# The quantised feed forward of the last layer: limits dropped, up's maxima regrouped, sigmoid ahead of the copies, the output stored in two parts

**Profile.** The page is one execution under the profiler, slowest core; times in us unless marked ns, Lnnn a source line. Parts: engine busy times, 40 slices in busy tenths (PEclk is TensorE's granted clock), DMA queues, the critical chain, the costliest instruction groups (busy, mean ns, idle before and its releaser), DMA issues.

```text
span 3097.8 us, 45959 instructions
## 1 busy us (share of the span) xinstructions
PE 2582.2 (83%) x18425; PEld 1875.7 (61%) x18425; DVE 1783.8 (58%) x4211; ACT 1041.5 (34%) x2389; POOL 517.6 (17%) x532
## 2 busy tenths in 40 slices
PE   6999898899999788886479959999964898986783
PEld 3666556544488677554368847878733777754542
DVE  4555434476511586738731136766577777769756
ACT  2333211133210133223411115554441556524344
POOL 3222200000031100002020023322201333311000
PEclk8989897899999787988689989999986999998786
DMA  3101000222120232000087621111002111100000
GB/s 120 27 22 27 8 27 1 87 68 71 59 74 28 76 116 70 1 3 0 2 343 259 241 80 55 55 47 47 29 0 103 56 61 63 48 31 3 4 0 14
DMA packets 46582, 187.83 MB, mean 61 GB/s; under 512 B 6401, under 2 KB 20129, under 8 KB 41761
## 3 DMA queue, kind: packets, MB, share of 16 engines
q1 hardware_dynamic: 44832, 180.70, 17.1%
q0 software_dynamic: 1536, 4.20, 0.4%
HBM read 174.61 MB, written 9.18 MB: 59 GB/s over the span
## 4 chain that ended last, share of the span: by engine, by line
PE 66%; DVE 19%; ACT 7%; issue 5%; POOL 2%; DMA 1%; DVEq 0%; SPq 0%; POOLq 0%; ACTq 0%
PE bank L522 54%; PE bank L2998 2%; PE bank L532 1%; ACT weights L3027 1%; PE bank L662 1%; PE bank L980 1%; PE bank L2044 1%; DVE L_xattn_scratch L1987 1%; DVE L_xattn_scratch L1985 1%; PE bank L1298 1%; PE bank L4055 1%; DVE stats L599 1%; PE bank L3186 1%; ACT L_xattn_scratch L1029 1%; DVE L_xattn_parts L3384 1%
## 5 line engine op out<-in xcount | busy, mean ns | idle before, releaser
L522 PE MATMUL bank<-L_xattn_parts 128*128 128x258 f32 (+1 forms) x2304 | 416.0, 335 | 28.4 <-DVE L_xattn_parts L3384 12.8
L522 PEld LDWEIGHTS bank<-L_xattn_parts 128*128 128x128 f32 x2304 | 344.8, 193 | 84.0 <-issue 43.0
L3125 POOL TENSOR_SCALAR weights<-weights,L_xattn_scratch 128x257 f32<-128x257 f32 x256 | 234.4, 934 | 487.9 <-DVE L_xattn_scratch L3068 487.9
L522 PE MATMUL bank<-L_ffn_scratch,weights 128*128 128x512 f32 (+2 forms) x548 | 233.3, 585 | 0.0
L522 PE MATMUL bank<-L_ffn_scratch 128*128 128x128 f32 (+4 forms) x1396 | 211.7, 306 | 11.7 <-DVE L_ffn_scratch L3648 10.7
L522 PEld LDWEIGHTS bank<-L_ffn_scratch 128*128 128x128 f32 (+3 forms) x1396 | 177.2, 184 | 39.9 <-issue 17.3
L3027 ACT ACTIVATE weights<-bank,L_xattn_scratch 128x257 f32<-128x257 f32 x256 | 118.2, 473 | 200.6 <-DVE L_xattn_scratch L3063 200.6
L522 PE MATMUL bank<-weights,L_xattn_scratch 128*128 128x512 f32 (+2 forms) x420 | 173.5, 560 | 13.9 <-DVE L_xattn_scratch L1181 10.8
L522 PEld LDWEIGHTS bank<-L_ffn_scratch,weights 128*128 128x128 f32 (+1 forms) x548 | 103.9, 199 | 128.9 <-issue 128.6
L522 PE MATMUL bank<-L_ffn_more_parts,L_ffn_parts 128*128 128x512 f32 x768 | 176.5, 392 | 0.0
L522 PE MATMUL bank<-L_xattn_scratch 128*128 128x64 f32 (+3 forms) x928 | 154.2, 320 | 25.3 <-ACT L_xattn_scratch L1035 16.5
(11 more groups left out here) (511 smaller groups left out, 4907.7 us busy)
## 6 DMA issues: line engine op xcount, KB each, us to landing
L_ffn_scratch<-in_s_Wgu SPq DMA_DIRECT2D x23, 2144.0 KB, 8.4
L_xattn_scratch<-in_ctx SPq DMA_DIRECT2D x54, 579.0 KB, 3.7
weights<-in_s_eW SPq DMA_DIRECT2D x32, 512.0 KB, 3.8
L_xattn_scratch<-in_ctx_twice SPq DMA_DIRECT2D x22, 579.0 KB, 3.8
XN<-in_s_eW SPq DMA_DIRECT2D x32, 256.0 KB, 2.7
L_xattn_scratch<-in_ctx SPq DMA_DIRECT2D x32, 193.0 KB, 2.4
weights<-in_ctx_twice SPq DMA_DIRECT2D x10, 579.0 KB, 3.8
weights<-in_ctx SPq DMA_DIRECT2D x10, 579.0 KB, 3.7
```

Source lines behind the costliest of these rows:

```text
L522: done = pe.e.matmul(out, lhsT=l, rhs=r, start=first and i == 0, stop=stop and i == n - 1)
L3125: g.e.tensor_scalar(p, p, total, None, ALU.mult).then_inc(*g.did("weights_divided"))
```

**Old kernel.**

| | us |
|---|---|
| median of 3 runs | 3098.39 |
| lowest, highest | 3092.77, 3098.83 |
| time of the profiled execution | 3099.12 |
| its span in the trace | 3097.8 |

**Computes.**

```python
BLOCK = 32
W_BITS = 4
ACT_BITS = 16

def act_qdq(x):
    qmax = 2.0 ** (ACT_BITS - 1) - 1.0
    scale = jnp.maximum(jnp.max(jnp.abs(x)) / qmax, 1e-12)
    return jnp.clip(jnp.round(x / scale), -qmax - 1.0, qmax) * scale

def fixed_qdq_u16(x):
    scale = 1.0 / 65536.0
    return jnp.clip(jnp.round(x / scale), 0.0, 65535.0) * scale
...
x = act_qdq(x)
up = act_qdq(x @ lpbq_dequant(w_up).T)
gate = act_qdq(x @ lpbq_dequant(w_gate).T)
sig = fixed_qdq_u16(jax.nn.sigmoid(gate))
gate = act_qdq(gate * sig)
o = act_qdq(gate * up)
return o @ lpbq_dequant(w_down).T
```

**Change tried.** All of it is in the last block, and in the store.

- The limits at qmax and -qmax - 1 are left out of all `act_qdq` steps: rounding takes one pass of VectorE less on the input (per half), on gate, on up, on the gated product and on the last product (per tile f). The limit of the sigmoid at 65535 stays.
- The largest values of the input are taken from the token-major tensor before it is turned, in two pieces, and no longer from the turned one in four.
- One projection of up in place of two (and then one more in place of one) stands on TensorE in front of the two steps of the scale of gate.
- The six largest values of up are spread over the steps as 1, 1, 2, 1, 1, 0, and the scale of up is taken a step earlier. ScalarE's copies of up follow that order and stand behind the step's sigmoid.
- ScalarE runs one sigmoid on a constant ahead of the copies of gate; it rescales the first two tiles of up before the last sigmoid and four behind it; in the stage of the last product up's rounding stands one tile ahead of the gated product's.
- x is stored in two transfers of four token tiles, each when its tiles are summed.

```diff
--- before.py
+++ after.py
@@ -3988,7 +3988,12 @@
 L3F_BANKS = 7
 
 
+
+UP_STEPS = (0, 1), (1, 2), (2, 4), (4, 5), (5, 6), (6, 6)
+
+
 def l3_ffn(c):
+
 
     m = l3_ffn_memory(c)
     l3_ffn_pe(c, m)
@@ -4008,7 +4013,8 @@
     m.scale = [(c.tmp(1), c.tmp(1)) for _ in range(5)]
     m.unit, m.both = c.tmp(1), c.tmp(1)
     m.up, m.gate = (c.tmp(L3F_HC * NT).rearrange("p (f n) -> p f n", f=L3F_HC) for _ in range(2))
-    m.x_parts, m.parts = c.tmp(4), [c.tmp(L3F_HC) for _ in range(4)]
+    m.x_parts, m.parts = c.tmp(2), [c.tmp(L3F_HC) for _ in range(4)]
+    m.table = c.tmp(1)
     m.sig = [c.tmp(NT) for _ in range(3)]
     m.bank = lambda n: n % L3F_BANKS
     return m
@@ -4031,7 +4037,7 @@
         for n in ns:
             o, h = divmod(n, 2)
             b = m.bank(2 * L3F_HC * call + n)
-            pe.wait_ge(at("x_rounded", 3 * h + 2), free.get(b))
+            pe.wait_ge(at("x_rounded", 2 * h + 1), free.get(b))
             mm(pe, B[b], [(w[:, k, o * P:(o + 1) * P], c.XT[:, k, h * HALF:(h + 1) * HALF]) for k in range(DC)]
                ).then_inc(*pe.did("projected"))
             free[b] = at("act_projected", 2 * L3F_HC * call + n)
@@ -4042,11 +4048,11 @@
     largest_pe(c, m.largest[0], 3, 0)
     pe.wait_ge(at("weights_flipped", len(m.flips) - 1))
     project(m.turned["gate"], 0, range(2 * L3F_HC))
-    project(m.turned["up"], 1, range(2))
+    project(m.turned["up"], 1, range(1))
     largest_turn_pe(c, m.largest[1], L3F_BANKS, 1)
-    project(m.turned["up"], 1, range(2, 3))
+    project(m.turned["up"], 1, range(1, 2))
     largest_spread_pe(c, m.largest[1], L3F_BANKS, 1)
-    project(m.turned["up"], 1, range(3, 2 * L3F_HC))
+    project(m.turned["up"], 1, range(2, 2 * L3F_HC))
     for i in (2, 3, 4):
         largest_pe(c, m.largest[i], L3F_BANKS, i)
     for f in range(L3F_HC):
@@ -4089,22 +4095,28 @@
     flips(range(4))
     turn_act(c, c.XT)
     flips(range(4, len(m.flips)))
+    a.e.activation(m.table, c.const("ones")[:, 0:1], ACT.Sigmoid).then_inc(*a.did("act_step"))
     for n in range(2 * L3F_HC):
         copies(m.gate, 0, n)
     a.wait_ge(a.last())
-    for f in range(L3F_HC):
-        copies(m.up, 1, 2 * f)
+    for f, (f0, f1) in enumerate(UP_STEPS):
         shift(m.gate[:, f], 1, None)
-        copies(m.up, 1, 2 * f + 1)
         if f:
             sigmoid(f - 1)
+        for i in range(2 * f0, 2 * f1):
+            copies(m.up, 1, i)
+    a.wait_ge(a.last())
+    for f in range(2):
+        shift(m.up[:, f], 2, None)
     sigmoid(L3F_HC - 1)
-    for f in range(L3F_HC):
+    for f in range(2, L3F_HC):
         shift(m.up[:, f], 2, None)
     for f in range(L3F_HC):
-        shift(m.gate[:, f], 3, None)
-        a.wait_ge(at("up_rounded", f))
+        a.wait_ge(at("shifted", L3F_HC + f))
         a.e.activation(m.up[:, f], m.up[:, f], ACT.Copy, bias=-ROUND).then_inc(*a.did("up_whole"))
+        if f:
+            shift(m.gate[:, f - 1], 3, None)
+    shift(m.gate[:, L3F_HC - 1], 3, None)
     for f in range(L3F_HC):
         shift(m.gate[:, f], 4, None)
 
@@ -4130,34 +4142,26 @@
             done = v.e.tensor_tensor(inv, inv, units, ALU.mult)
         done.then_inc(*v.did("scales"))
 
-    for n in range(4):
-        h, k = divmod(n, DC)
-        v.wait_ge(at("features", n))
-        absmax(v, m.x_parts[:, n:n + 1], c.XT[:, k, h * HALF:(h + 1) * HALF]).then_inc(*v.did("dve_step"))
+    v.wait_ge(c.normals[TILES - 1])
+    for h in range(2):
+        absmax(v, m.x_parts[:, h:h + 1], c.xn_flat[:, h * NT:(h + 1) * NT]).then_inc(*v.did("dve_step"))
     scale(m.x_parts, 0)
     sc, inv = m.scale[0]
     v.wait_ge(v.last())
     for h in range(2):
         x = c.XT[:, :, h * HALF:(h + 1) * HALF]
+        v.wait_ge(at("features", 2 * h + 1))
         v.e.tensor_scalar(x, x, inv, ROUND, ALU.mult, ALU.add).then_inc(*v.did("x_rounded"))
         v.wait_ge(v.last())
-        v.e.tensor_scalar(x, x, ROUND, L3F_QMAX, ALU.subtract, ALU.min).then_inc(*v.did("x_rounded"))
-        v.wait_ge(v.last())
-        v.e.tensor_scalar(x, x, -L3F_QMAX - 1.0, sc, ALU.max, ALU.mult).then_inc(*v.did("x_rounded"))
+        v.e.tensor_scalar(x, x, ROUND, sc, ALU.subtract, ALU.mult).then_inc(*v.did("x_rounded"))
 
     def largest_of(y, call, f):
         v.wait_ge(at("act_projected", 2 * (HC * call + f) + 1))
         absmax(v, m.parts[call][:, f:f + 1], y[:, f]).then_inc(*v.did("dve_step"))
 
-    def clip(x, n, signal):
-
-        v.wait_ge(at("shifted", n))
-        v.e.tensor_scalar(x, x, ROUND + L3F_QMAX, ROUND - L3F_QMAX - 1.0, ALU.min, ALU.max).then_inc(*v.did(signal))
-
     def round_gate(f):
         x = m.gate[:, f]
-        clip(x, f, "dve_step")
-        v.wait_ge(v.last())
+        v.wait_ge(at("shifted", f))
         v.e.tensor_scalar(x, x, ROUND, m.unit, ALU.subtract, ALU.mult).then_inc(*v.did("gate_rounded"))
 
     def gate(f):
@@ -4175,24 +4179,23 @@
     scale(m.parts[0], 1)
     v.wait_ge(v.last())
     v.e.tensor_scalar(m.unit, m.scale[1][0], 1.0 / L3F_UNIT, None, ALU.mult).then_inc(*v.did("dve_step"))
-    for f in range(HC):
+    v.wait_ge(v.last())
+    for f, steps in enumerate(UP_STEPS):
         round_gate(f)
         if f:
             gate(f - 1)
-        largest_of(m.up, 1, f)
-    scale(m.parts[1], 2)
+        for i in range(*steps):
+            largest_of(m.up, 1, i)
+        if steps[1] == HC and steps[0] < HC:
+            scale(m.parts[1], 2)
     gate(HC - 1)
     scale(m.parts[2], 3)
     v.wait_ge(v.last())
     v.e.tensor_tensor(m.both, m.scale[2][0], m.scale[3][0], ALU.mult).then_inc(*v.did("dve_step"))
     for f in range(HC):
-        clip(m.up[:, f], HC + f, "up_rounded")
-    for f in range(HC):
         x = m.gate[:, f]
-        v.wait_ge(at("shifted", 2 * HC + f))
-        v.e.tensor_scalar(x, x, ROUND, L3F_QMAX, ALU.subtract, ALU.min).then_inc(*v.did("dve_step"))
-        v.wait_ge(v.last(), at("up_whole", f))
-        v.e.scalar_tensor_tensor(out=x, in0=x, scalar=-L3F_QMAX - 1.0, in1=m.up[:, f], op0=ALU.max, op1=ALU.mult
+        v.wait_ge(at("shifted", 2 * HC + f), at("up_whole", f))
+        v.e.scalar_tensor_tensor(out=x, in0=x, scalar=ROUND, in1=m.up[:, f], op0=ALU.subtract, op1=ALU.mult
                                  ).then_inc(*v.did("dve_step"))
         v.wait_ge(v.last())
         absmax(v, m.parts[3][:, f:f + 1], x).then_inc(*v.did("dve_step"))
@@ -4201,9 +4204,7 @@
     for f in range(HC):
         x = m.gate[:, f]
         v.wait_ge(at("shifted", 3 * HC + f))
-        v.e.tensor_scalar(x, x, ROUND, L3F_QMAX, ALU.subtract, ALU.min).then_inc(*v.did("dve_step"))
-        v.wait_ge(v.last())
-        v.e.tensor_scalar(x, x, -L3F_QMAX - 1.0, sc, ALU.max, ALU.mult).then_inc(*v.did("rounded"))
+        v.e.tensor_scalar(x, x, ROUND, sc, ALU.subtract, ALU.mult).then_inc(*v.did("rounded"))
     for t in range(TILES):
         v.wait_ge(at("output", t))
         v.e.tensor_tensor(c.X[:, t, :], B[t][:, :D], c.X[:, t, :], ALU.add).then_inc(*v.did("added"))
@@ -4228,10 +4229,13 @@
         for i, (name, body) in enumerate(todo):
             c.begin(name, todo[i + 1][0] if i + 1 < len(todo) else None)
             body(c)
+        stored = c.named("x_stored")
+        for n in range(2):
+            tiles = slice(n * TILES // 2, (n + 1) * TILES // 2)
+            sp.wait_ge(c.at("added", tiles.stop - 1))
+            sp.e.dma_start(out[:, tiles], c.X[:, tiles]).then_inc(*sp.did("x_stored", 16))
         sp.wait_ge(*c.ends())
-        stored = c.named("x_stored")
-        sp.e.dma_start(out, c.X).then_inc(*sp.did("x_stored", 16))
-        sp.e.wait_ge(stored.sem, 16)
+        sp.e.wait_ge(stored.sem, 32)
 
 
 def kernel(**inputs):
```

**Outcome.** The kernel needs nearly the same time, 0.43% less.

| | before | changed |
|---|---|---|
| median of 7 runs | 3096.42 us | 3081.36 us |
| lowest, highest | 3092.77, 3100.61 | 3076.72, 3087.33 |
| time of the profiled execution | 3099.12 | 3080.59 |
| its span in the trace | 3097.8 | 3079.3 |

The ratio of the runs is 0.9957 (the two medians alone give 0.9951), with a 95% interval of 0.9947 to 0.9967: faster by 10 to 16 us (0.0033 and 0.0053 of 3096.42), which is clear of the noise and small. The two spans lie 18.5 us apart, more than that. In these executions the last block began at 2959.33 us before and at 2955.24 after; these 4.1 us lie ahead of the change, in blocks whose instructions are the same. Over the six traces of this document that start scatters from 2954.89 to 2963.33 us. So the traces are compared from the block's first weight transpose on: 138.47 us before (3097.8 - 2959.33), 124.06 us after, 14.4 us less.

A forecast was written before the change was run, and what follows sets the result against it. The last block's end was taken as bound by a chain passing between PE, DVE and ACT, a saved pass counting only where its engine holds it; 3.8 + 2.5 + 1.9 + 3.5 + 0.7 + 1.1 = 13.5 us gave 3085 us, between 3079 and 3090.

The forecast's parts named there:

- Up to the first sigmoid: Last block up to the first sigmoid: a pass over x, a shorter wait for gate's scale, table load and a copy, together 3.8 us.
- the wrong row: Gate's scale: one projection of up less was to save about 1.3 of the 2.04 us waited there.
- taking x's maximum earlier: Input of the last block: brings nothing more, because PE turns weights until 2967.3 and takes the maximum only then.
- A clip less in each step: Steps after the first sigmoid, DVE the limit: each missing clip saves 0.6 to 0.7 us, 2.5 us in all.
- The forecast wait for the last sigmoid: In the steps behind the first sigmoid: a small new wait, allowed for within the 2.5 us.
- From gate's second scale to the first product: After gate's second scale: ACT has most of up's six shifts behind it and DVE's clips are gone, 1.9 us.
- Up's scale a step earlier: In the steps: up's scale comes earlier but its round trip still stops DVE, so nothing is counted for the move.
- The last product: DVE stays the limit, 2.4 us a tile against ACT's 2.0, and loses five further passes of 0.70: 3.5 us.
- the final rounding: Last rounding ahead of PE: loses one pass, 0.7 us.
- The store: End of the kernel: half of the store behind the last sum should save 1.1 us, an estimate.
- The counter-case: Last block: ACT takes over the chain, only 3.8 + 1.1 us remain, 3093.5 us; within 0.2% was given 0.07.

**Why the prediction was right, and which steps of it were not.**

It forecast 3085 us and a gain of 13.5 us. Measured were 3081.36 us and a ratio of 0.9957 (0.9947 to 0.9967) to the kernel before, 10 to 16 us; between the two traces the last block became 14.4 us shorter. Of the 3.6 us between 3085 and 3081.36, 2.0 lie in the start: three runs of the kernel before had a median of 3098.39 us, seven have 3096.42.

**The main cause is the limits left out. VectorE works without a pause from the first multiplication by a sigmoid to the next scale, that of up, and again through the last product, so a pass lost there shortens the block; of the 26 passes of about 0.7 us that it lost, the time of some 13 (9.3 / 0.7) had stood on the chain.** With the limits put back into the changed kernel and all else kept, the time went back to 0.9990 of that before (0.9978 to 1.0002), and 10.2 us came back in the stretches where executions agree. With the limits left out of the kernel before and nothing else changed, the ratio was 0.9974 (0.9962 to 0.9987), and those stretches lost 9.3 us. Beside these 9.3, the 14.4 us consist of the order of the work, 3.8 us (1.1 at gate's scale, 1.9 from there to the first multiplication by a sigmoid, 0.8 up to the first product), and the store, 1.4 us. TensorE's long stretches, in which executions scatter, add nothing on balance: some 0.5 us lost ahead of gate's scale and 0.5 gained in the output projection.

Step by step (a shift is ScalarE's pass that scales a tile and rounds it by adding 12582912; a rounding of up is its pass that takes this number off again):

- *Up to the first sigmoid, 3.8 us.* The traces show 3.25: 1.33 us from the block's first weight transpose to gate's first shift, 1.92 behind it. The pass over x is worth 0.73 us, and the table load of 1.28 us and a copy left the chain. From gate's last maximum to its first shift 4.44 us pass against 5.52, so one projection of up less is worth 1.1 (1.3 was forecast). But the forecast took it out of the wrong row: the 2.04 us that TensorE spends between turning and spreading gate's largest values are still there, as one projection stands in them in both kernels. What went is the wait ahead of the turn; VectorE waited 1.50 us for the turned values and now waits 0.36. Most of what is missing was lost where TensorE projects gate: from its start to ScalarE's last copy of gate 23.57 us passed against 23.16, as the granted clock of its first 8 us was 0.66 against 0.71. No run shows that the change did this: a kernel with the same work up to there had 0.62. That taking x's maximum earlier would bring nothing by itself is borne out: VectorE had it 3.5 us before TensorE, busy with the weights, gave it back turned.
- *A clip less in each step, 2.5 us up to gate's second scale.* Measured 2.23 (34.33 to 32.10 us from the first multiplication by a sigmoid). A step with one maximum of up takes 4.91 us (from one rounding of gate to the next) against 5.63 (from one clip to the next). The forecast wait for the last sigmoid is there with 0.58 us.
- *From gate's second scale to the first product, 1.9 us.* Measured 2.72 (4.41 to 1.69).
- *Up's scale a step earlier, counted as nothing.* This step was wrong as put. With up's maxima one a step again (and the last sigmoid ahead of up's shifts) the first product started 1.7 us later: gate's second scale came 0.7 us earlier, but ScalarE's shifts of up then stood behind it and cost 2.4. The trip of the largest value from VectorE through TensorE and back does stop VectorE either way, as forecast; what the move buys is ScalarE's time behind it, and the 1.9 us forecast for the stretch behind gate's second scale had counted on that without saying so. Nor is it a gain of its own: with the limits back in, the stretch from the first multiplication by a sigmoid to the first product was 38.94 us long against 38.74 before, since ScalarE then waits for VectorE's clips of up.
- *The last product, 3.5 us, and the final rounding, 0.7.* Measured 3.64 and 0.73. VectorE needed 2.39 us a tile (product to product), ScalarE 1.99 (shift to shift), as forecast.
- *The store, 1.1 us.* Measured 1.37 (4.08 to 2.71 us from the last sum to the end), and 1.42 with the two stores alone. The estimate of 1.1 came without a working.
- *The output projection, not in the forecast.* From its start to the first sum 20.02 us passed against 20.49, with the same work. The granted clock of its first 8 us was 0.74 against 0.68; the six traces differ more than that there (0.62 to 0.81, see the last section), so this 0.5 us lies within the scatter.

That the sum came within 1 us of the 14.4 is in part luck: two steps forecast 0.3 and 0.6 us too high offset one forecast 0.8 us too low.

The counter-case, ScalarE taking over the chain so that VectorE's passes save nothing, came about only ahead of the first product, where ScalarE's shifts and roundings of up end the wait: VectorE waits 1.52 us there in the changed kernel. Two roundings (1.89 us) stand in that chain where the kernel with the limits left out alone has one (0.95), and the last product is no faster for it (17.00 against 16.99 us); no run tests this part of the new order alone. From the first multiplication by a sigmoid to up's scale VectorE waits for nothing.

On the table load, the Trainium skill, ScalarE: Activation LUTs, section "What ACT_TABLE_LOAD costs", gives about 1,283 ns for the load and with a drain of some 1,380 ns about 2.66 us for a switch. The load agrees with the 1.28 us of the trace; the drain does not show in this chain, where the copy before the load ends at 3004.19 and the sigmoid starts at 3005.51, 1.32 us for the switch. For this kernel the measured 1.32 us counts.

**What to carry to other kernels.**

Before taking passes off an engine, follow the chain through the stretch: a pass is worth its full time where its engine waits for nothing (here 0.7 us each), and nothing where it ends before a wait for another engine (the two clips of gate ahead of the first sigmoid: with the limits left out alone, VectorE's wait for that sigmoid grew from 1.95 to 3.19 us, and gate's first shift and the first multiplication by it lay as far apart as before, 7.13 us). An earlier result pays only if the engine behind it can start on it: the new order between the first sigmoid and the first product gained 0.8 us without the clips and nothing with them, so such parts of a change are measured together as well as alone, and not summed. Where runs scatter by more than a part is worth, compare stretches between two fixed instructions of the traces.

**What was not expected of the hardware.**

TensorE starts both long projections of the block (gate's and the output's) at 0.5 of its full clock, after time in which it had little or nothing to do (in the kernel before, no matmul for 3.0 and 3.7 us right ahead of them), and how long it stays there differs between executions. The first 8 us of the output projection in the changed kernel, in the kernel before with only the limits left out, and in the changed one with up's largest values taken one a step again (stretch, length, busy us and instructions of PE, PEld, DVE, ACT and POOL, granted clock, DMA share, GB/s):

```profile
3053.13:3061.13 8.00, 8.00 (x28) 6.73 (x29) 3.77 (x5) 4.35 (x5) 0.00 (x0) 0.74 0.00 0
```

```profile
3059.36:3067.36 8.00, 8.00 (x30) 6.84 (x31) 3.77 (x5) 4.36 (x5) 0.00 (x0) 0.81 0.00 0
```

```profile
3059.46:3067.46 8.00, 8.00 (x23) 6.54 (x24) 3.77 (x5) 4.35 (x5) 0.00 (x0) 0.62 0.00 0
```

All three run the same instructions from the last scale to the sums, and reach the projection 1.99 us behind its shift; yet the clock's mean is 0.62 to 0.81, which at levels of 0.5 and 1 makes 3.0 to 6.1 us of these 8 at half ((1 - mean) / 0.5 x 8), and from the start of the projection to the first of the eight sums 20.02, 19.50 and 21.03 us passed: the lower the mean clock, the longer. The Trainium skill, TensorE: Matmul & The Clock Gate, section "What's actually happening", says that the point at which the clock rises varies by ±500 ns. The runs here agree that it varies and show a wider spread, 3 us between the shortest and the longest, and the measurement decides. A difference of a microsecond in such a stretch between two single traces says nothing about a change. No run was made to hold the clock up.

The store of 1,024 KB took 3.9 us to land and one of 512 KB 2.6: half the size saves 1.3 us, and another 1.3 us (an estimate from these two times, 2.6 less the 1.3 that 512 KB add) do not depend on it.
